# Picking the condition weights for both samples of a pair in one matmul

## The diff under test

`w0n` becomes 64 partitions by 8192 columns. It holds four copies of the 16 weights, loaded by four DMAs of 256 KB: copies 0 and 1 in the left half of the columns, 2 and 3 in the right half; VectorE fills the other halves with zeros. The one-hot has 64 rows by 64 pairs, rows 0 to 31 for the first sample of a pair, rows 32 to 63 for the second. Copies 1 and 3 meet one-hot rows that are zero, since no id is over 15. One matmul of 64 rows, 128 output rows and 64 columns then gives both samples' channel, where two of 16 rows and 64 output rows did before. The identity is added to two diagonals instead of one.

```diff
--- before.py
+++ after.py
@@ -142,7 +142,7 @@
         tab = [t.rearrange("p (q n) -> p q n", q=HG) for t in (part_of(gbuf, 16, HG * TAB / 256), area(48, HG * TAB / 256))]
         xq = area(56, 64).rearrange("p (f k d b) -> p f k d b", f=2, k=2, d=C)
 
-        w0n = area(56, 16)
+        w0n = area(56, 32)
 
         trow = area(88, 4)
         trowi = area(92, 4, I32)
@@ -195,7 +195,7 @@
         pcoli = small[:, 9:10].bitcast(I32)
         tcol = small[:, 16:24]
         tcoli = small[:, 24:32].bitcast(I32)
-        onehot = sb("onehot", [NID, B], F32)
+        onehot = sb("onehot", [4 * NID, PAIRS], F32)
         zrow = sb("zrow", [P, P], F32)
         one_xs = sb("one_xs", [P, 1], F32)
         twin = sb("twin", [P, C], F32)
@@ -340,9 +340,10 @@
             for n, row in enumerate((ids0, len1, ids2)):
                 sp.dma_start(ids[:, n, :], row.rearrange("(o b) -> o b", o=1).to_broadcast([P, B])).then_inc(ids_loaded, 16)
             sp.dma_start(len3i, len3.rearrange("(b o) -> b o", o=1)).then_inc(ids_loaded, 16)
-            for quarter in range(4):
-                cols = slice(quarter * (C * C // 4), (quarter + 1) * (C * C // 4))
-                sp.dma_start(w0n[0:NID, cols], w0.rearrange("i c d -> i (c d)")[:, cols]).then_inc(w0_loaded, 16)
+            for copy in range(4):
+                q = copy // 2
+                sp.dma_start(w0n[NID * copy:NID * (copy + 1), q * C * C:(q + 1) * C * C],
+                             w0.rearrange("i c d -> i (c d)")).then_inc(w0_loaded, 16)
 
             def load_x(i, l):
 
@@ -557,13 +558,12 @@
         @block.tensor
         def _(pe):
 
-            pe.wait_ge(w0_ready, 1)
-            src = w0n[0:NID, :].rearrange("i (c d) -> i d c", d=C)
+            pe.wait_ge(w0_ready, 2)
+            src = w0n[0:4 * NID, :].rearrange("i (m d) -> i d m", d=C)
             for dgroup in range(8):
                 for e in range(8):
-                    for q in range(2):
-                        mm = nc.tensor.matmul(ps[q * C:(q + 1) * C, dgroup, e * PAIRS:(e + 1) * PAIRS], src[:, 8 * dgroup + e, :],
-                                              onehot[:, :].rearrange("i (n q) -> i q n", q=2)[:, q, :], start=True, stop=True)
+                    mm = nc.tensor.matmul(ps[:, dgroup, e * PAIRS:(e + 1) * PAIRS], src[:, 8 * dgroup + e, :],
+                                          onehot[:, :], start=True, stop=True)
                 mm.then_inc(pick_summed, 1)
             pe.wait_ge(pick_copied, 8)
 
@@ -1133,15 +1133,20 @@
             ts, tt, stt = nc.vector.tensor_scalar, nc.vector.tensor_tensor, nc.vector.scalar_tensor_tensor
 
 
+            for q in range(2):
+                nc.vector.memset(w0n[2 * NID * q:2 * NID * (q + 1), (1 - q) * C * C:(2 - q) * C * C], 0.0)
             dve.wait_ge(iota_done, 3)
             dve.wait_ge(ids_loaded, 64)
             nc.vector.tensor_copy(idf[:, :, :], ids[:, :, :])
             link(nc.vector.tensor_copy(pcol, pcoli))
-            ts(onehot[:, :], idf[0:NID, 0, :], pcol[0:NID, :], None, ALU.is_equal)
+            pair_ids = idf[:, 0, :].rearrange("p (n q) -> p q n", q=2)
+            ts(onehot[0:2 * NID], pair_ids[0:2 * NID, 0], pcol[0:2 * NID, :], None, ALU.is_equal)
+            ts(onehot[2 * NID:4 * NID], pair_ids[2 * NID:4 * NID, 1], float(2 * NID), pcol[2 * NID:4 * NID, :], ALU.add, ALU.is_equal)
             dve.wait_ge(w0_loaded, 64)
-            diag = w0n[0:NID, 0:C * C]
-            diag = bass.AP(diag.tensor, diag.offset, [diag.ap[0], [C + 1, C]])
-            ts(diag, diag, 1.0, None, ALU.add).then_inc(w0_ready, 1)
+            for q in range(2):
+                own = w0n[2 * NID * q:2 * NID * (q + 1), q * C * C:(q + 1) * C * C]
+                own = bass.AP(own.tensor, own.offset, [own.ap[0], [C + 1, C]])
+                ts(own, own, 1.0, None, ALU.add).then_inc(w0_ready, 1)
             nc.vector.tensor_copy(tcol, tcoli)
             nc.vector.tensor_copy(trow[:, :], trowi[:, :])
             link(nc.vector.tensor_copy(len3f, len3i))
```

## What the kernel has to compute

```python
# layer 0: a 64 x 64 weight per sample, one of 16, chosen by the sample's id
x = x + einsum('bct,bcd->bdt', x, weights[condition])
# layer 1: causal convolution over the steps with a state-space kernel, masked by length
x = x + (irfft(rfft(x, 2L) * rfft(K1, 2L))[:L] + x * D1) * mask1
# layer 2: linear over the 1024 steps, plus a low-rank adapter chosen by sample
x = x + x @ weight.T + bias + scale[id] * ((x @ a[id].T) @ b[id].T)
# layer 3: as layer 1, with the mask on input and output
x = x + L3(x)
```

## Where the time went without the edit

| | |
|---|---|
| median of 3 runs | 1691.84 us (1686.25 to 1692.43) |
| profiled execution | 1686.25 us, span 1684.4 us |
| TensorE busy | 1572.3 us (93%) |
| VectorE busy | 1033.4 us (61%) |
| ScalarE busy | 528.5 us (31%) |
| GpSimd busy | 822.0 us (49%) |

### Its profile

The page is one execution under the profiler, slowest core; times in us unless marked ns, Lnnn a source line. Parts: engine busy times, 40 slices in busy tenths (PEclk is TensorE's granted clock), DMA queues, the critical chain, the costliest instruction groups (busy, mean ns, idle before and its releaser), DMA issues.

```text
span 1684.4 us, 30702 instructions
## 1 busy us (share of the span) xinstructions
PE 1572.3 (93%) x12183; PEld 1028.3 (61%) x12183; DVE 1033.4 (61%) x1345; ACT 528.5 (31%) x674; POOL 822.0 (49%) x365
## 2 busy tenths in 40 slices
PE   6777767999999999999999999999999999999996
PEld 6776654474747475656566665656574747474744
DVE  7787775656575656565655565656566665656532
ACT  4444431332323232232323232323232323232211
POOL 2000032438292928384746556555556574738434
PEclk9989879999999999999999999999999999999998
DMA  7799957253534444352526253535352626262314
GB/s 226 270 353 338 359 206 198 44 129 83 100 102 93 107 87 122 72 137 59 150 47 158 52 141 68 137 72 137 67 142 52 147 52 142 67 142 62 83 47 100
DMA packets 425956, 216.82 MB, mean 129 GB/s; under 512 B 337144, under 2 KB 412416, under 8 KB 423872
## 3 DMA queue, kind: packets, MB, share of 16 engines
q1 hardware_dynamic: 409728, 176.67, 42.1%
q10 hardware_dynamic: 16192, 39.67, 6.4%
HBM read 94.19 MB, written 71.76 MB: 99 GB/s over the span
## 4 chain that ended last, share of the span: by engine, by line
PE 83%; DVE 7%; DMA 6%; issue 3%; ACT 1%; POOL 0%; POOLq 0%; DVEq 0%; SPq 0%; ACTq 0%
PE ps L745 39%; PE ps L784 7%; PE ps L675 7%; DMA arena<-in_x_dram 5%; PE ps L710 5%; PE ps L737 5%; PE ps L753 5%; PE ps L797 4%; PE ps L679 3%; PE ps L618 3%; PE ps L727 2%; PE ps L723 1%; PE ps L565 1%; DVE arena L1355 1%; DVE arena L1509 1%
## 5 line engine op out<-in xcount | busy, mean ns | idle before, releaser
L745 PE MATMUL ps<-arena,w2t 128*128 128x512 f16 x3072 | 681.3, 379 | 0.0
L745 PEld LDWEIGHTS ps<-arena,w2t 128*128 128x128 f16 x3072 | 300.4, 98 | 362.3
L531 POOL TENSOR_TENSOR arena<-arena 128x1024 f32<-128x1024 f16 x64 | 150.8, 2356 | 551.7 <-DMA arena<-arena 534.0
L1515 DVE TENSOR_SCALAR arena<-ps,biasx 128x512 f32<-128x512 f32 x128 | 94.4, 748 | 204.0 <-ACT arena L1079 203.8
L1079 ACT ACTIVATE arena<-ps,biasx 128x512 f16<-128x512 f32 x128 | 87.1, 687 | 421.1 <-PE ps L753 421.1
L507 POOL TENSOR_TENSOR arena<-arena 128x1024 f32<-128x1024 f32 x32 | 73.0, 2280 | 288.4 <-DMA arena<-tab_scratch 226.4
L618 PE MATMUL ps<-arena 128*128 128x128 f32 x1024 | 145.3, 305 | 49.1 <-DMA arena<-in_x_dram 27.1
L618 PEld LDWEIGHTS ps<-arena 128*128 128x128 f32 x1024 | 136.8, 217 | 55.4 <-issue 24.3
L710 PE MATMUL ps<-arena 128*128 128x512 f16 (+1 forms) x768 | 138.2, 331 | 8.1 <-DVE arena L1434 8.1
L784 PE MATMUL ps<-arena 128*128 128x256 f16 (+1 forms) x1536 | 138.4, 247 | 3.2 <-DVE arena L1509 3.0
L534 POOL TENSOR_TENSOR arena<-arena,one_xs 128x1024 f32<-128x1024 f32 x64 | 135.2, 2112 | 5.0
(11 more groups left out here) (213 smaller groups left out, 2156.3 us busy)
## 6 DMA issues: line engine op xcount, KB each, us to landing
arena<-in_x_dram SPq DMA_DIRECT2D x64, 512.0 KB, 8.0
out_dram<-arena SPq DMA_DIRECT2D x64, 512.0 KB, 3.0
gbuf<-x_scratch SPq DMA_DIRECT2D x120, 256.0 KB, 3.7
arena<-krow_scratch SPq DMA_DIRECT2D x32, 512.0 KB, 4.5
x_scratch<-arena ACTq DMA_DIRECT2D x14, 1024.0 KB, 9.3
x_scratch<-arena ACTq DMA_DIRECT2D x14, 896.0 KB, 8.6
arena<-tab_scratch SPq DMA_DIRECT2D x32, 200.0 KB, 2.6
w2t<-in_L_cond_weight_dram ACTq DMA_DIRECT2D x8, 512.0 KB, 3.5
```

The lines of the kernel that those rows point to most:

```text
L531: nc.gpsimd.tensor_tensor(past[:, h % 2].rearrange("p (k t) -> p k t", k=NBLK), x3t[:, h % 2, 0], x3t[:, h % 2, 1], ALU.add).then_inc(past ...
L745: nc.tensor.matmul(ps[:, 4 + o % 3, :], w2t[:, o, part, k, :], xx[:, :, k, :], start=(k == 0 and q == 0), stop=False)
```

## A guess before measuring

It took VectorE's angles and ScalarE's copies, not TensorE, to bound the phase before stage 0. TensorE's -0.3 us and VectorE's 0 to +4 gave about +1 to +1.5 on 1691.84: 1693 us, range 1686 to 1700.

## Measured

The kernel now needs 0.92% more time.

The kernel became slower: 1707.07 us (median of 6 runs, 1700.51 to 1709.77) against 1691.33 us (median of 6 runs before), a ratio of 1.0092 with a 95% interval of 1.0077 to 1.0107, or about 15.7 us. That lies above the predicted range.

The account below looks back on a forecast made before the run.

Parts of the forecast that it names:

- the sum: Whole kernel: -0.3 us from TensorE, 0 to +4 us from VectorE, so about +1 to +1.5 us on 1691.84.
- The price of a wide record: Picking matmuls before stage 0: 128 wide records between 75 and 150 ns each, 9.6 to 19.2 us, likely about 14.
- the upper bound of 150 ns: Price of a record with 128 columns a side, taken as 8.4/56 us, capping the new picking records.
- The larger load: Weights' load before the picking: the fourfold load, 1 MB, should land before it is needed; no time given.
- The fills: VectorE's two new fills at the start: about 2.7 us each; pushing GpSimd's fill later could move stage 0 by 0 to 4 us.
- What bounded the phase before: End of the picking: ScalarE waits for VectorE's angles before its sixth group, ending at about 30.9 us however fast TensorE was.
- TensorE's share: Picking phase: only TensorE's last small wait, about 0.3 us, lies on the path; nearly all of some 5 us saved is off it.

## Afterwards

### Why the prediction was wrong

The prediction said about 1 us slower, within a range up to 1700 us; the kernel became 15.7 us slower (1707.07 against 1691.33 us). The main cause is that a matmul record with 128 stationary columns costs 2.9 times one with 64 in this phase (220 against 75 ns), so that half as many take 28.1 us instead of 19.1; the second is that the fourfold load of the weights lands 4.7 us after VectorE is ready for it. Two terms of the sum failed.

**The price of a wide record: the main cause.** The prediction put a record of 128 stationary and 64 moving columns between one of 64 by 64 (75 ns) and one of 128 by 128 (150 ns), so that half as many would take 9.6 to 19.2 us. They took 28.1 us, above both bounds. That this is the larger part of the loss was shown in both directions. With wide matmuls alone in the kernel before, the phase took 28.35 us and the kernel 9.8 us longer (1699.25 against 1689.44 us). With the changed kernel's matmuls split again into narrow ones, all else kept, the phase was back at 18.96 us and the ratio fell from 1.0092 to 1.0040.

The step that failed is the upper bound of 150 ns. It was the mean of 56 records of stage 0, 8.4 us in all, and these ran at two clocks: the first 32 took 5.52 us, the next 24 only 2.84. Up to 34.8 us they start 213 ns apart, and 112 from there on, where the trace has its first entry on TensorE's clock, full clock. Ahead of that entry the profile's clock column shows 1.00 only for want of one. In the run with 32 transposes in place of the picking the trace lists half the clock for part of stage 0, and there such records are 213 ns apart too, and 112 once it lists the full clock; so 213 ns is their price at the lower level (1.2 GHz) and 112 at the full one (2.4 GHz). The picking lies wholly ahead of that entry, before and after the change, so its narrow records (75 ns) and its wide ones (220 ns) are both prices of the lower level. The bound that belonged there was 213 ns, or 27.3 us for 128 records, and the measured 28.1 is close to that. Nor does a record with 64 moving columns lie below one with 128: with the identity as both operands, the picking's records (64 moving) and those of stage 0 behind it (128 moving) were both 213 ns apart until the clock rose.

When those matmuls on the identity were run with 128 moving columns, the mean of the picking's records fell from 215 to 132 ns. That is the clock as well: the records were 213 ns apart up to 15.7 us, where the trace has its first entry of full clock, and 112 from there on. With 64 moving columns TensorE was busy for 27.6 us on end and stayed at the lower level. The times of these two are from single runs, but in every other trace too the first entry of full clock comes only in stage 0, 2.9 to 5.9 us after its start, except where TensorE had had 128 moving columns before. What a wide record with 64 moving columns costs at full clock no run shows.

What it isn't: the number of rows (221 ns with 16, 220 with 64, 215 with 128), the step between the stationary columns (215 ns side by side, 221 apart), or VectorE's fills. The two halves of PSUM's partitions matter a little: narrow records in turn between them cost 75 ns, mostly in the same half 91 ns. The wide form gives this up as well, but 16 ns a record is a small part of the 145 by which a record grew. That the stationary width sets the price is what is left, and the split back to 64 columns (74 ns) confirms it; why twice the width costs more than twice the time was not found.

The Trainium skill, TensorE: Matmul & The Clock Gate, section LDWEIGHTS (loading the stationary operand), says that a weight load's time goes by its columns and not by its rows. The measured 221, 220 and 215 ns for 16, 64 and 128 rows agree. It gives the columns divided by 1.2 as the load's ns. An estimate from that page is 53 ns more for 128 columns than for 64, and the measured step from 91 to 215 ns, with 64 moving columns in both, is 124 ns; here the measurement decides.

The same page of the Trainium skill, in its part on packing small matmuls, has matmuls whose outputs lie in different column groups run side by side. The 75 ns in turn against 91 ns in the same half agree in direction, and the size here is 16 ns.

**The larger load: a third of the loss or somewhat more.** The prediction said that 1 MB of weights should land before it is needed, and worked out no time for it. It was needed at 10.8 us and landed at 15.5. With the new loads alone, in the kernel before and without the fills, VectorE waited 5.39 us for them, stage 0 started 5.5 us late, and the kernel took 1696.34 against 1689.44 us. TensorE's first matmul stands behind the same wait, so nothing could absorb it. The row that should have warned was the list of DMA issues: four loads of 64 KB had a median of 5.0 us from issue to landing and were issued from 2.8 to 4.5 us, so by estimate the small load was itself there only at about 9.5 us, shortly before VectorE came to it at 10.5. Whether it is the bytes, the 16 destination partitions of each DMA, its rows of 16 KB or the loads of x issued behind it that make it slow wasn't tried.

**The fills: nothing.** The prediction allowed 0 to 4 us for VectorE and GpSimd holding each other up. The fills took 3.47 us each rather than 2.7, GpSimd's fill stayed at 3.10 to 10.02 us, and VectorE's one-hot was ready at 10.83 instead of 10.60 us, long before the weights. With the fills and the load but narrow matmuls the ratio was 1.0040, with the load alone 1.0042.

**What bounded the phase before: right in the outcome, not in the wait.** The prediction said that TensorE's 19 us were hardly on the path, because ScalarE waits for VectorE's angles between the fifth and the sixth group, and put TensorE's share at 0.3 us. With TensorE cut to 6 us, stage 0 started 1.8 us earlier, and the kernel was as fast as before (ratio 0.9993, 0.9982 to 1.0004). So there was next to nothing to gain. But in the kernel before ScalarE did not wait for the angles: it waited for TensorE's fifth group until 22.89 us, had copied it at 24.08, and the angles had been there since 23.86. TensorE's pace therefore cost 0.24 us at the end and another 1.54 us ahead of the Sin, whose table load of 1.28 us could not start earlier. The sum missed that, and the 1.5 us did not reach the end.

The claim also held in one direction only. With a longer phase ScalarE waits for TensorE ahead of seven of the eight groups, and the added 9 us count in full. That TensorE had little to give by being faster said nothing of what it would cost by being slower, and the prediction used only the first half of that.

### What to carry to other kernels

An engine close behind the bound has little to win and all to lose, so the price of its new instructions deserves a wide upper bound even where its gain is worth nothing. Halving the number of matmuls by doubling the stationary width doesn't halve their time. Take a price from records at the same clock as the stretch that it is meant for, and look first whether a mean mixes two clocks: here neighbours of one shape went from 213 to 112 ns apart although the profile's clock column showed 1.00 for both, as it does where the trace has no entry. Data that the first instruction waits for must be priced by its own landing, as replicating it fourfold to save later work moves the start of everything.

### What the runs showed of the hardware

In float32 and at the lower clock level, records of 128 stationary columns were 213 to 220 ns apart, with 64 and with 128 moving columns, and with 16, 64 and 128 rows. At the full level those of 128 by 128 were 112 ns apart. Records of 64 by 64 cost 74 to 75 ns at the lower level when outputs alternated between the halves of PSUM's partitions, and 91 ns when they mostly didn't; no run has them at the full level.

TensorE began the picking at the lower level. With 128 moving columns it was granted the full clock 4.9 us later, at 15.7 us; where it then had nothing to do from 16.9 us on, the granted clock fell to 0.50 at 19.1 us and was 1.00 again at 32.8 us, in stage 0, which had begun at 29.4. With 64 moving columns it stayed at the lower level through 19 to 28 us of unbroken work.

Loading the weights in four DMAs of 256 KB, issued from 2.8 us on, took until 15.5 us: 1.05 MB in 12.7 us, about 83 GB/s, with small loads and the first of x beside them. In the third to the sixth slice of the same kernel's page the DMA engines moved 316 to 349 GB/s.
